# Head-masked keys in eight slots, scores on 64-partition quadrants of TensorE

## The diff under test

For 16 heads, `spread` multiplies each tile of keys with a mask of eight slots in which head h and head h + 8 share a slot (partitions 0 to 63 hold heads 0 to 7, partitions 64 to 127 heads 8 to 15). GpSimd alone writes the eight slots. The score matmuls of half g of the heads contract the 64 partitions of that half. VectorE's spreads, and TensorE's wait for them, go out in these stages; l0x, which has 8 heads and matmuls of its own, stays as it was.

```diff
--- before.py
+++ after.py
@@ -54,7 +54,7 @@
     "rstd": per_stage(l0f=T, rest=T // 2),
     "xn": per_stage(rest=T),
     "keys_pool": per_stage(l0a=T, l0x=T, l1x=T, l2a=T, l2x=T, l3a=T, l3x=T),
-    "keys_dve": per_stage(l0a=T, l0x=T, l1x=T, l2a=T, l3a=T, l3x=T),
+    "keys_dve": per_stage(l0x=T),
     "top": per_stage(l0a=2 * T, l1x=2 * T, l2x=T, l3a=2 * T, l3x=2 * T, l3g=T, l3h=T),
     "rden": per_stage(l0a=T, l1x=T, l2a=T, l2x=T, l3a=T, l3x=T, l3g=T, l3h=T),
     "less": per_stage(l0a=2 * T, l0x=T, l0f=1, l2x=T, l3a=2 * T, l3g=T, l3h=T),
@@ -288,19 +288,14 @@
 
 
         POOL_HEADS = 10
-        MORE_POOL_HEADS = {"plain": 14}
 
         def spread(eng, ops, a, t, lo, hi, who):
 
             n, H = a["n"], a["heads"]
-            if a["kind"] == "topk":
-                lo, hi = (0, 16) if who == "pool" else (0, 0)
-                if who == "dve":
-                    return
-            if a["kind"] in MORE_POOL_HEADS:
-                share = MORE_POOL_HEADS[a["kind"]]
-                lo, hi = (0, share) if who == "pool" else (share, 16)
-            lo, hi = lo * H // 16, hi * H // 16
+            if H == 16:
+                lo, hi = 0, 8
+            else:
+                lo, hi = lo * H // 16, hi * H // 16
             if t % 4 == 0:
                 a["k_ready"](eng, t // 4)
             if t >= 2:
@@ -308,7 +303,7 @@
             elif "before_keys" in a:
                 a["before_keys"](eng, t)
             kt = a["k"][:, t * P:(t + 1) * P].rearrange("p (o k) -> p o k", o=1).broadcast_to([P, hi - lo, P])
-            mask = W("head_mask" if H == 16 else "head_mask8")[:, lo:hi].rearrange("p (h o) -> p h o", o=1)
+            mask = W("row_mask" if H == 16 else "head_mask8")[:, lo:hi].rearrange("p (h o) -> p h o", o=1)
             ops.tensor_tensor(keys[t % 2][:, lo:hi, :], kt, mask.broadcast_to([P, hi - lo, P]), ALU.mult)\
                .then_inc(sem["keys_" + who], 1)
 
@@ -320,13 +315,12 @@
             if g == 0:
                 pe.wait_ge(sem["keys_pool"], at(n, "keys_pool", t + 1))
                 fill(pe, f"{n}.s{t}", fulls=2, reads=a["parts"])
-            if g == 1 and a["kind"] != "topk":
-                pe.wait_ge(sem["keys_dve"], at(n, "keys_dve", t + 1))
             mem = memory(f"{n}.s{t}")
+            rows = slice(64 * g, 64 * g + 64)
             for b in range(2):
                 mm = nc.tensor.matmul(mem[64 * b:64 * b + 64, 512 * g:512 * g + 512],
-                                      a["q"][:, t * P + 64 * b:t * P + 64 * b + 64],
-                                      keys[t % 2][:, 8 * g:8 * g + 8, 64 * b:64 * b + 64], start=True, stop=True)
+                                      a["q"][rows, t * P + 64 * b:t * P + 64 * b + 64],
+                                      keys[t % 2][rows, 0:8, 64 * b:64 * b + 64], start=True, stop=True)
             mm.then_inc(full(f"{n}.s{t}"), 1)
 
         def transposes_tensor(pe, a, t, g):
@@ -483,9 +477,6 @@
 
             nxt = a["next"]
             lag = 3 if a.get("wo") else 1
-            if not a.get("spread_early"):
-                spread(dve, nc.vector, a, 0, POOL_HEADS, 16, "dve")
-            spread(dve, nc.vector, a, 1, POOL_HEADS, 16, "dve")
             for t in range(T + 3):
                 if t < T:
                     a.get("softmax", softmax_vector)(dve, a, t)
@@ -502,8 +493,6 @@
                 if t >= first:
                     for u in range(0 if t == first else t - lag - 1, min(t - lag, T)):
                         ln_apply(dve, nxt, u)
-                if t + 2 < T:
-                    spread(dve, nc.vector, a, t + 2, POOL_HEADS, 16, "dve")
                 lead(nxt, "vector", t - T, dve)
                 lead(a["n"], "vector", ("step", t), dve)
             for u in range(T + 2 - lag, T):
@@ -1588,8 +1577,6 @@
             leads[n, "tensor", 1] = [lambda pe: values_tensor(pe, n + ".v", W(wv), ctxT)]
             leads[n, "scalar", 1] = [lambda act: values_copy(act, n + ".v", a["v"], 0)]
             leads[n, "vector", 1] = [lambda dve: values_copy(dve, n + ".v", a["v"], 1)]
-            a["spread_early"] = True
-            leads[n, "vector", 1].append(lambda dve: spread(dve, nc.vector, a, 0, POOL_HEADS, 16, "dve"))
             leads[n, "tensor", 2] = [lambda pe: half_q_tensor(pe, n, 0, wq)]
             leads[n, "scalar", 2] = [lambda act: half_q_scalar(act, n, 0, bq)]
             leads[n, "tensor", ("step", 0)] = [lambda pe: half_T_tensor(pe, n, 1)]
@@ -2382,7 +2369,7 @@
     pos = np.arange(SEQ)
     feature = np.arange(P)
     put("c", "ident", np.eye(P, dtype=np.float32))
-    put("c", "head_mask", (feature[:, None] // 8 == np.arange(16)[None]).astype(np.float32))
+    put("c", "row_mask", (feature[:, None] % 64 // 8 == np.arange(8)[None]).astype(np.float32))
     put("c", "head_mask8", (feature[:, None] // 16 == np.arange(8)[None]).astype(np.float32))
     decay = np.exp(-0.01 * np.abs(pos[:, None] - pos[None]).astype(np.float32)) / np.float32(np.sqrt(128))
     put("c", "decay", np.tile(decay.astype(np.float32), (2, 1)))
```

## The program it belongs to

```python
H = 16
HD = D // H          # 8
qh = q.reshape(b, s, H, HD).transpose(0, 2, 1, 3)
scores = jnp.einsum('bhqd,bhkd->bhqk', qh, k_rec) / math.sqrt(d)
scores = scores * decay[None, None, :, :]
attn = jax.nn.softmax(scores, axis=-1)
out = jnp.einsum('bhqk,bhkd->bhqd', attn, v_rec)
out = out.transpose(0, 2, 1, 3).reshape(b, s, d)
return out @ W_o
```

## Baseline

| | us |
|---|---|
| median of 3 runs | 1129.35 |
| lowest and highest | 1125.85, 1131.47 |
| the profiled execution: span | 1133.2 |
| TensorE (PE) busy | 718.2 |
| VectorE (DVE) busy | 765.2 |
| ScalarE (ACT) busy | 342.3 |
| GpSimd (POOL) busy | 494.7 |

### One profiled run, no edit

One profiled execution on the slowest core, in us unless ns is written; L12 is line 12 of the kernel. 1 busy time (PEld: TensorE's weight loads), 2 busy tenths in 40 slices (PEclk: granted clock), 3 DMA queues, 4 the chain that ended last, 5 costly groups with the idle time before them and its releaser, 6 DMA issues.

```text
span 1133.2 us, 14761 instructions
## 1 busy us (share of the span) xinstructions
PE 718.2 (63%) x4950; PEld 411.0 (36%) x4950; DVE 765.2 (68%) x2766; ACT 342.3 (30%) x582; POOL 494.7 (44%) x353
## 2 busy tenths in 40 slices
PE   6874564784558745952234317778796668877785
PEld 3351231331325513531112214444453446434653
DVE  6756765347769579579999993576675665456643
ACT  2332122231215202431111114333352345234541
POOL 3653623003056017466454331465654981386411
PEclk9876876795769857995655556897896899888988
DMA  9000000000000030000000000000000000000000
GB/s 333 1 1 0 1 1 0 1 0 1 0 1 2 1 134 1 1 1 1 1 1 1 1 0 1 1 1 2 1 1 1 1 1 1 1 1 1 1 1 19
DMA packets 6442, 14.64 MB, mean 13 GB/s; under 512 B 224, under 2 KB 5472, under 8 KB 5600
## 3 DMA queue, kind: packets, MB, share of 16 engines
q1 hardware_dynamic: 6368, 13.71, 3.4%
HBM read 13.19 MB, written 0.52 MB: 12 GB/s over the span
## 4 chain that ended last, share of the span: by engine, by line
DVE 42%; PE 37%; issue 8%; ACT 7%; POOL 5%; DMA 0%; DVEq 0%; POOLq 0%; ACTq 0%
DVE scratch L1647 9%; PE psum L260 7%; DVE best L1640 6%; PE psum L327 5%; PE psum L341 3%; PE psum L353 3%; PE psum L2157 2%; DVE keys L312 2%; DVE prob L2056 2%; DVE top L435 2%; POOL rstd L230 2%; DVE xn L212 2%; DVE bn L205 1%; PE psum L1955 1%; PE psum L368 1%
## 5 line engine op out<-in xcount | busy, mean ns | idle before, releaser
L341 PE MATMUL psum<-w_c,prob 128*128 128x128 f32 x416 | 80.1, 330 | 144.9 <-POOL prob L1668 107.2
L228 POOL TENSOR_SCALAR var_eps<-mv 128x2 f32<-128x2 f32 x60 | 14.4, 239 | 289.1 <-DVE mv L207 289.0
L327 PE MATMUL psum<-keys,qT 128*64 128x512 f32 x384 | 121.5, 730 | 23.0 <-POOL keys L312 14.5
L341 PEld LDWEIGHTS psum<-w_c,prob 128*128 128x128 f32 x416 | 54.2, 165 | 190.1 <-POOL prob L1668 108.7
L524 ACT ACTIVATE prob<-prob 128x512 f32<-128x512 f32 (+1 forms) x72 | 48.2, 679 | 159.1 <-POOL prob L1665 73.3
L312 POOL TENSOR_TENSOR keys<-kcT,w_c 128x1792 f32<-128x1792 f32 (+1 forms) x24 | 79.8, 3326 | 22.2 <-PE psum L327 20.3
L543 ACT COPY probT<-psum 128x512 f32<-128x512 f32 x96 | 55.9, 585 | 107.8 <-PE psum L341 107.4
L1647 DVE MATCH_REPLACE8 scratch<-best,scratch 128x64 f32<-128x64 f32 x384 | 75.8, 256 | 0.0
L312 POOL TENSOR_TENSOR keys<-kT,w_c 128x1280 f32<-128x1280 f32 x24 | 59.3, 2477 | 32.6 <-ACT kT L243 12.2
L238 PE MATMUL psum<-w_c,xn 128*128 128x128 f32 x72 | 26.3, 450 | 70.6 <-DVE xn L212 69.8
L212 DVE TENSOR_SCALAR xn<-x_res,mv,rstd 128x128 f32<-128x128 f32 x96 | 46.6, 544 | 19.3 <-POOL rstd L230 19.3
(11 more groups left out here) (353 smaller groups left out, 1875.5 us busy)
## 6 DMA issues: line engine op xcount, KB each, us to landing
w_early<-in SPq DMA_DIRECT2D x1, 3698.0 KB, 12.5
w_early<-in_0f SPq DMA_DIRECT2D x1, 1745.0 KB, 12.1
w<-in SPq DMA_DIRECT2D x1, 1353.5 KB, 17.3
w_early<-in SPq DMA_DIRECT2D x1, 1220.0 KB, 14.5
w<-in SPq DMA_DIRECT2D x1, 1155.0 KB, 21.4
w_early<-in_0x SPq DMA_DIRECT2D x1, 1116.5 KB, 10.0
keys<-in_ctx SPq DMA_DIRECT2D x2, 512.0 KB, 7.9
x_res<-in_x SPq DMA_DIRECT2D x1, 512.0 KB, 4.2
```

The costliest lines, as they stand in the source:

```text
L327: mm = nc.tensor.matmul(mem[64 * b:64 * b + 64, 512 * g:512 * g + 512], a["q"][:, t * P + 64 * b:t * P + 64 * b + 64], keys[t % 2][:, 8 * ...
L341: mm = nc.tensor.transpose(mem[:, p * P:(p + 1) * P], prob[t % 2][:, p * P:(p + 1) * P], W("ident"))
```

## Timing with the edit

Slower: a run takes 1.6% more time than it did.

The changed kernel takes 1148.83 us (median of 4 runs, 1147.42 to 1150.52), the kernel before, run beside it, 1130.01 us. The ratio is 1.0157 with a 95% interval of 1.0126 to 1.0188: slower by 1.6%, about 19 us. The profiled execution took 1149.06 us with a span of 1147.2 us; its mean granted TensorE clock is 0.727 of full speed, against 0.772 before.

A forecast was written before the change was run, and what follows sets the result against it. No single engine was taken to bound all six stages; of 16 us of VectorE spreads on the chain 12 counted, plus 2 for GpSimd's shorter spread: 1129 - 14 = 1115, a few tenths given back, so 1116 us, between 1102 and 1129.

The forecast's parts named there:

- the term for the score matmuls: Six attention stages, TensorE: score matmuls keep their count and 512 columns, so their time was expected unchanged.
- VectorE's spreads in the stages l0a, l2a and l3a: VectorE's key spreads on the chain there, 4.4 + 5.9 + 5.9 = 16 us, of which 12 us counted as gain.
- a little in l3x and l1x: GpSimd's shorter key spread cuts the wait for keys in l3x and l1x, about 2 us.
- three quarters of that counted: Of 16 us of VectorE spreads on the chain, 12 us counted, since the next wait soon takes over.
- the median of about 1.2 us that the forecast took: VectorE's spreads taken out by the change: 24 of about 1.2 us, beside 16 of about 0.4 us.
- the two halves would seldom run side by side: Score matmuls of the two head halves mostly have transposes issued between them, so they seldom overlap.
- The strongest way to the other side: Some 80 64-row score pairs on the chain each grow 0.25 us, 20 us in all: 1135 us; slower given 0.09.

## Looking back

### Why the prediction was wrong

The change was forecast to win 14 us and cost 19 (1148.8 us). Point by point:

- The main cause of the slowdown is TensorE's granted clock. With score matmuls that contract 64 partitions, issued with transposes between the two halves, the clock fell to half at the start of two attention stages, l0a (the first) and l3x (the last), and did not come back within them: in l3x TensorE worked 38.0 of 38.0 us at half clock, where the kernel before had returned to full after some 6.5 us at half. Those stages took 56.9 and 61.6 us instead of 48.6 and 40.2. With the contraction alone put back to 128 partitions they took 36.3 and 36.1 us and the kernel 1098.9 us; with the contraction alone cut to 64 partitions the old kernel took 1214.2 us instead of 1130.5. The effect is no fixed rule: in stage l2a of the changed kernel the clock came back with 64 rows after 17.4 us of unbroken work at half, and l2a took 40.0 us with either number of rows; in stages l1x and l3a it did not fall. Why fewer rows hold the clock down, and how much of the loss comes from an earlier fall and how much from a missing return, stays open.
- The step that failed is the term for the score matmuls, put at nothing with "I expect their time unchanged". For one clock level it was right: four records of a half take 1.08 us at full and 1.97 us at half clock with 64 rows as with 128. It took the clock as given, while the rows changed the clock, and everything on TensorE slowed with it (a transpose group from 0.66 to 1.12 us). The Trainium skill, "TensorE: Matmul & The Clock Gate", under "What's actually happening", says that the gate is set by how busy the engine has been recently. If busy is read as the profile's busy share, an unbroken 38 us should have returned the clock; this case's measurement says otherwise, and it decides.
- That the gain would come from VectorE's spreads in the stages l0a, l2a and l3a, and a little in l3x and l1x, was right in kind and too small in size: 14 us forecast, 31.6 us measured when only the spreads were changed. l0a and l3a gave 12.3 and 13.1 us where about 4.4 and 5.9 us were read from the chain of waits and three quarters of that counted; l2a, read at 5.9 us, gave only 2.7 us, and l3x and l1x, put at about 2 us together, gave 4.1 and 0.1 us. The spreads on VectorE were also longer where they counted most than the median of about 1.2 us that the forecast took: eight of them took 12.3 us in l0a and 13.2 us in l3a, 1.5 and 1.7 us each. Another reason is how the chain was read. It gave a spread on VectorE 0.04 us and put the 1.84 us behind it down to "issue":

```profile
53.41 0.04 DVE keys L312
53.45 1.84 issue
55.30 0.74 DVE prob L424 x2
```

The timeline shows that the spread itself lasted 1.97 us, up to the multiplication that follows it (start, duration, engine and line):

```profile
53.41 1.97 DVE L312 TENSOR_TENSOR keys<-kT,w_c 128x768 f32<-128x768 f32 x1
...
55.30 1.27 DVE L424 TENSOR_TENSOR prob<-psum,w_c 128x512 f32<-128x512 f32 x2
```

So part of the chain's "issue" share was spread time as well. The clock of these stages rose too, in l0a from 0.88 to 1.00 and in l3a from 0.91 to 1.00, with VectorE's spreads gone and 128 rows kept; how the gain divides between the two was not tried apart.
- That the two halves would seldom run side by side was right: only where no transposes stand between them (the first tile, and the top-k stage l2x) do four quadrants of the array, 64 rows by 64 columns each, overlap. It was also where the change left time unused: with every tile's halves issued side by side, they take 1.09 us together instead of 1.08 us each, and the kernel takes 1088.5 us.
- The strongest way to the other side was said to be that 64-row pairs overlap worse, for 20 us. They do not (1.08 us for a pair of score matmuls at full clock in both kernels). The loss came through the clock, which was not among the ways considered.

### What to carry to other kernels

A matmul that uses fewer rows of the array takes the same time at the same clock, but it can cost the whole stage its clock: here 64 rows instead of 128 turned a gain of 31.6 us into a loss of 19 us, in stages where TensorE was busy for 53.9 of 56.9 and 57.8 of 61.6 us. Before giving up rows, look at the stages where TensorE is nearly full and the granted clock there, and if half the rows are enough, try the two row halves issued back to back so that they overlap; here that took the kernel from 1148.8 to 1088.5 us. In a chain of waits, read a long "issue" piece behind a short piece of an engine against the timeline before calling it overhead.

### What the runs showed of the hardware

- The granted clock does not follow busy time alone: 38.0 of 38.0 us busy at a clock of 0.50 with 64-row score matmuls, 27.5 of 27.5 us busy at 1.00 with 128-row ones, in the same stage (l3x) with the same list of matmuls. Nor do 64 rows always keep it down: in stage l2a of the changed kernel it rose from 0.50 to 1.00 after 17.4 us of unbroken work with 64-row score matmuls.
- Four 64x64 quadrants overlap almost fully when their matmuls stand next to each other: eight records in 1.09 us at full clock, against 1.08 us for four. The Trainium skill, "TensorE: Matmul & The Clock Gate", under "Why this matters for your kernels", says that a matmul that contracts 32 rows alone takes as long as one that contracts 128 and that the gain is concurrency of tiles. With 64 rows the trace agrees with both (1.08 us for a half with 64 rows as with 128, 1.09 us for two halves side by side).
